# Reordering the opening loads, casts and copies of a graph attention kernel, with more ones matmuls

### Which function is being tuned?

```python
h_all = jnp.einsum('nf,rof->rno', x, W).reshape(r, n, h, d)
h_src = h_all[edge_type, src]
h_dst = h_all[edge_type, dst]
scores = jnp.einsum('ehd,hd->eh', h_src, attn_src) + jnp.einsum('ehd,hd->eh', h_dst, attn_dst)
scores = jnp.where(scores > 0, scores, NEG_SLOPE * scores)
...
out = jax.ops.segment_sum(h_src * w[..., None], dst, num_segments=n)
x = _layernorm(x + out.reshape(n, h * d), axis=-1)
```

### What does the change do?

The loads are dealt anew to the two queues: the first part of W leads ScalarE's queue, x comes as tiles 0 and 1 and then 2 to 4, and the loads of the attention vectors and of the edges are issued after the fourth chunk of W has landed. ScalarE casts chunk 2 of W ahead of the first copy and chunk 3 ahead of the second; tile 0 is handled by itself, with the casts of x for tiles 1 to 3 between its copies, and later casts of x come two copies sooner. The last cast of the score columns follows the copy of tile 5's chunk 2. VectorE's edge test moves from before `low_x(2)` into the loop over the score columns. The index is turned one tile later, and 13 instead of 9 matmuls of ones run first.

```diff
--- before.py
+++ after.py
@@ -47,13 +47,14 @@
 WCOLS = SCOL + 2 * R * H
 PART = MAIN * HD
 EARLY = 6
+FIRST = 2
 XH = 8
 XG = 5
 REC = 4 * GE
 HOTS = 8
 AHEAD = 6
 HB = 4
-WARM = 9
+WARM = 13
 
 OP, OT, OE, OG = 125, 4, 500, 100
 
@@ -295,7 +296,7 @@
         block = ctx.enter_context(nc.Block())
 
         SLOT_STEPS = -(-GROUPS // RING) + 1
-        INDEX_AT, TURN_AT, ENDS_AT = (9, 10), 13, 14
+        INDEX_AT, TURN_AT, ENDS_AT = (10, 11), 13, 14
         cols_of = lambda c: slice(c * HCOLS, (c + 1) * HCOLS) if c < 4 else slice(ACOL, SCOL)
 
         raw_of = lambda c: slice(KT * cols_of(c).start, KT * cols_of(c).stop)
@@ -334,15 +335,17 @@
             def load_W(c):
                 sp.dma_start(Wf[:, raw_of(c)], WT[:, raw_of(c)]).then_inc(w_in[c + 1], 16)
 
-            sp.dma_start(xf[:, 0, 0, :, :].rearrange("p k n -> p (k n)"), xT[0, :, 0, :, :].rearrange("p k n -> p (k n)")).then_inc(xt_in[0], 16)
-            sp.dma_start(Wf[:, 0:HCOLS], WT[:, 0:HCOLS]).then_inc(w_in[0], 16)
-            load_W(1)
-            load_W(3)
+            sp.dma_start(xf[:, 0, 0:FIRST, :, :].rearrange("p j k n -> p (j k n)"), xT[0, :, 0:FIRST, :, :].rearrange("p j k n -> p (j k n)")).then_inc(xt_in[0], 16)
+            sp.dma_start(Wf[:, HCOLS:2 * HCOLS], WT[:, HCOLS:2 * HCOLS]).then_inc(w_in[1], 16)
+            load_W(2)
+            sp.dma_start(xf[:, 0, FIRST:XG, :, :].rearrange("p j k n -> p (j k n)"), xT[0, :, FIRST:XG, :, :].rearrange("p j k n -> p (j k n)")).then_inc(xt_in[1], 16)
+            sp.wait_ge(w_in[4], 16)
+            for a, v in enumerate((attn_src, attn_dst)):
+                sp.dma_start(attn_b[:, a, :], v.rearrange("(o h) d -> o (h d)", o=1).to_broadcast([P, F])).then_inc(attn_in, 16)
             sp.wait_ge(pads, 2)
             load_edges(dstE, dst, dst_in)
             sp.dma_start(nxt[0:SPRAY, :], lanes(dst)[1:SPRAY + 1, 0:2]).then_inc(dst_in, 16)
             sp.dma_start(nxt[SPRAY:FULL, :], dst[FULL * 2 * GE:FULL * 2 * GE + 2].rearrange("(g e) -> g e", g=1)).then_inc(dst_in, 16)
-            sp.dma_start(xf[:, 0, 1:XG, :, :].rearrange("p j k n -> p (j k n)"), xT[0, :, 1:XG, :, :].rearrange("p j k n -> p (j k n)")).then_inc(xt_in[1], 16)
             load_W(4)
             load_xT(1)
             sp.wait_ge(pads, 4)
@@ -794,10 +797,9 @@
 
         @block.scalar
         def _(act):
-            act.dma_start(Wf[:, HCOLS:2 * HCOLS], WT[:, HCOLS:2 * HCOLS]).then_inc(w_in[1], 16)
-            act.dma_start(Wf[:, raw_of(2)], WT[:, raw_of(2)]).then_inc(w_in[3], 16)
-            for a, v in enumerate((attn_src, attn_dst)):
-                act.dma_start(attn_b[:, a, :], v.rearrange("(o h) d -> o (h d)", o=1).to_broadcast([P, F])).then_inc(attn_in, 16)
+            act.dma_start(Wf[:, 0:HCOLS], WT[:, 0:HCOLS]).then_inc(w_in[0], 16)
+            for c in (1, 3):
+                act.dma_start(Wf[:, raw_of(c)], WT[:, raw_of(c)]).then_inc(w_in[c + 1], 16)
 
             def keep_W(c):
                 for k in range(KT):
@@ -805,7 +807,7 @@
                     nc.scalar.copy(WS[0][:, k, cols_of(c)], Wf[:, raw_of(c)].rearrange("p (k n) -> p k n", k=KT)[:, k, :]).then_inc(wt_hi, 1)
 
             def keep_x(n):
-                act.wait_ge(xt_in[0 if n == 0 else n // XG + 1], 16)
+                act.wait_ge(xt_in[0 if n < FIRST else n // XG + 1], 16)
                 if n >= XH:
                     act.wait_ge(h_mm, 4 * (n - XH) + 4)
                     act.wait_ge(sc_mm, n - XH + 1)
@@ -828,23 +830,27 @@
             keep_x(0)
             keep_W(0)
             keep_W(1)
-            for n in range(EARLY):
+            keep_W(2)
+            keep_chunk(0, 0)
+            keep_W(3)
+            keep_x(1)
+            keep_chunk(0, 1)
+            keep_x(2)
+            keep_chunk(0, 2)
+            keep_x(3)
+            keep_chunk(0, 3)
+            for n in range(1, EARLY):
                 keep_chunk(n, 0)
-                if n == 0:
-                    keep_W(2)
+                if n == 1:
+                    keep_W(4)
+                else:
+                    keep_x(n + 2)
                 keep_chunk(n, 1)
-                if n == 0:
-                    keep_W(3)
+                keep_chunk(n, 2)
                 if n == EARLY - 1:
                     act.wait_ge(wsc_made, 18)
                     nc.scalar.copy(WS[0][:, :, SCOL:WCOLS], wsc[:, :, :, :, :].rearrange("p k a r h -> p k (a r h)")).then_inc(ws_hi, 1)
-                keep_chunk(n, 2)
-                if n == 0:
-                    keep_x(1)
                 keep_chunk(n, 3)
-                keep_x(n + 2)
-                if n == 1:
-                    keep_W(4)
             act.wait_ge(edges_ok, 1)
             for n in range(EARLY):
                 keep_tail(n)
@@ -999,11 +1005,6 @@
             for c in range(4):
                 low_W(c)
             low_x(1)
-            dve.wait_ge(dst_in, 5 * 16)
-            v.tensor_tensor(neE[:, 1:2 * GE], dstE[:, 1:2 * GE], dstE[:, 0:2 * GE - 1], ALU.is_lt).then_inc(flag_steps, 1)
-            v.tensor_tensor(bad[:, 0:1], nxt[:, 0:1], dstE[:, 2 * GE - 1:2 * GE], ALU.is_lt).then_inc(flag_steps, 1)
-            dve.wait_ge(flag_steps, 2)
-            v.tensor_reduce(bad[:, 1:2], neE[:, 1:2 * GE], axis=AXX, op=ALU.max).then_inc(flag_steps, 1)
             low_x(2)
             dve.wait_ge(attn_in, 32)
             for c in range(5):
@@ -1013,6 +1014,12 @@
                     products(c, a)
                 for a in range(2):
                     score_columns(c, a)
+                if c == 1:
+                    dve.wait_ge(dst_in, 5 * 16)
+                    v.tensor_tensor(neE[:, 1:2 * GE], dstE[:, 1:2 * GE], dstE[:, 0:2 * GE - 1], ALU.is_lt).then_inc(flag_steps, 1)
+                    v.tensor_tensor(bad[:, 0:1], nxt[:, 0:1], dstE[:, 2 * GE - 1:2 * GE], ALU.is_lt).then_inc(flag_steps, 1)
+                    dve.wait_ge(flag_steps, 2)
+                    v.tensor_reduce(bad[:, 1:2], neE[:, 1:2 * GE], axis=AXX, op=ALU.max).then_inc(flag_steps, 1)
                 low_x(c + 3)
             dve.wait_ge(bad_mm, 1)
             v.tensor_reduce(unsorted[:, :], psX[1][0:1, 256:258], axis=AXX, op=ALU.max).then_inc(flag_steps, 1)
```

### Where does the old version spend its time?

One profiled execution on the slowest core, in us unless ns is written; L12 is line 12 of the kernel. 1 busy time (PEld: TensorE's weight loads), 2 busy tenths in 40 slices (PEclk: granted clock), 3 DMA queues, 4 the chain that ended last, 5 costly groups with the idle time before them and its releaser, 6 DMA issues.

```text
span 718.5 us, 13003 instructions
## 1 busy us (share of the span) xinstructions
PE 555.8 (77%) x2807; PEld 399.6 (56%) x2807; DVE 513.6 (71%) x1450; ACT 351.6 (49%) x1177; POOL 414.2 (58%) x465
## 2 busy tenths in 40 slices
PE   7989999994577878777878777877877777778570
PEld 5978899993244555455555545554554545445340
DVE  5955323111568778978898987898789788788885
ACT  4543445545035455536555546454564554645432
POOL 0000100003777777777777777777777777777792
PEclk9999999997559999999999999999999999999886
DMA  7049879975657766767666666677766777664113
GB/s 238 1 197 351 285 273 302 340 289 160 185 148 191 195 169 173 198 182 197 177 177 195 191 192 178 169 192 187 195 176 172 187 191 195 187 162 116 24 51 128
DMA packets 76258, 134.96 MB, mean 188 GB/s; under 512 B 43752, under 2 KB 51085, under 8 KB 73010
## 3 DMA queue, kind: packets, MB, share of 16 engines
q1 hardware_dynamic: 55908, 77.14, 33.4%
q0 software_dynamic: 19168, 55.52, 30.1%
q10 hardware_dynamic: 1104, 1.47, 0.7%
HBM read 100.97 MB, written 33.11 MB: 187 GB/s over the span
## 4 chain that ended last, share of the span: by engine, by line
POOL 32%; issue 25%; PE 20%; DMA 12%; DVE 6%; POOLq 2%; ACT 1%; SPq 1%; DVEq 0%; ACTq 0%
POOL G L540 32%; PE psH L605 14%; DMA G<-table,idx 8%; PE psE L605 3%; DMA xf<-in_xT 3%; PE psH L755 2%; POOLq L536 2%; DVE M L1322 1%; DVE st L1366 1%; DVE accW L1341 1%; DMA table<-hbuf 0%; ACT xres L942 0%; DVE xlo L974 0%; PE psE L723 0%; DVE mv L1369 0%
## 5 line engine op out<-in xcount | busy, mean ns | idle before, releaser
L540 POOL DMA_INDIRECT G<-table,idx x392 | 375.6, 958 | 203.4 <-issue 112.7
L755 PE MATMUL psH<-M,onehot 128*128 128x264 f32 x880 | 256.3, 421 | 69.2 <-DVE M L1322 68.3
L755 PEld LDWEIGHTS psH<-M,onehot 128*128 128x128 f32 x880 | 165.1, 202 | 119.4 <-issue 54.1
L865 ACT ACTIVATE apart<-iota_f,negslot 128x128 f32<-128x128 f32 x440 | 151.9, 393 | 6.7 <-DMA table<-hbuf 3.0
L1322 DVE TENSOR_TENSOR M<-G,psH 128x528 f32<-128x528 f32 x220 | 151.5, 696 | 0.8 <-PE psH L746 0.8
L1341 DVE TENSOR_TENSOR accW<-psH,accW 128x264 f32 x220 | 94.6, 430 | 34.4 <-PE psH L755 24.7
L873 ACT ACTIVATE onehot<-apart 128x256 f32<-128x256 f32 x220 | 88.2, 401 | 7.0 <-PE psH L755 6.9
L905 ACT COPY ssx<-G 128x16 f32 x220 | 29.9, 204 | 109.1 <-POOLq L531 92.0
L605 PE MATMUL psH<-WSh,xh 128*128 128x448 f32 x200 | 74.5, 373 | 3.2 <-ACT WSh L805 2.0
L825 ACT COPY hbuf<-psH 128x448 f32<-128x448 f32 x92 | 49.1, 536 | 52.8 <-PE psH L605 52.8
L605 PE MATMUL psH<-WSl,xh 128*128 128x448 f32 x200 | 74.4, 372 | 0.3 <-DVE WSl L970 0.2
(11 more groups left out here) (181 smaller groups left out, 569.9 us busy)
## 6 DMA issues: line engine op xcount, KB each, us to landing
table<-hbuf SPq DMA_DIRECT2D x22, 1088.0 KB, 5.9
drow<-dst_d SPq DMA_DIRECT2D x22, 640.0 KB, 6.1
sdw<-sdst_d SPq DMA_DIRECT2D x220, 48.0 KB
typ<-typ_d SPq DMA_DIRECT2D x44, 160.0 KB, 6.0
G<-table,idx POOLq DMA_INDIRECT x392
msk<-mask_d SPq DMA_DIRECT2D x22, 160.0 KB
xres<-in_x SPq DMA_DIRECT2D x6, 512.0 KB
xf<-in_xT SPq DMA_DIRECT2D x4, 640.0 KB, 9.9
```

The costliest lines, as they stand in the source:

```text
L540: nc.gpsimd.indirect_dma_start(G[:, g % RING, t, :], None, table, bass.IndirectOffsetOnAxis(ap=idx[:, g, t:t + 1], axis=0)).then_inc(gath[ ...
L755: mm = nc.tensor.matmul(psP[s % 2][:, 0:ROW], onehot[:, s % HOTS, t, :], M[:, s % MSGS, t, :], start=t == 0, stop=t == T - 1)
L865: a_ = nc.scalar.activation(apart[:, s % 2, t, :], iota_f[:, :], ACT.Abs, bias=negslot[:, s, t:t + 1])
```

### What were the times without the change?

| | |
|---|---|
| median of 3 runs | 719.6 us (718.83 to 721.07) |
| profiled execution, own time | 720.32 us |
| profiled execution, span | 718.5 us |
| mean granted TensorE clock | 0.926 |
| PE busy in the span | 555.8 us (77%) |
| VectorE (DVE) busy | 513.6 us (71%) |
| GpSimd (POOL) busy | 414.2 us (58%) |
| ScalarE (ACT) busy | 351.6 us (49%) |
| first real matmul / last matmul of the table stage ends | 7.21 us / 168.3 us |

### What was expected?

TensorE, working in order, was taken to set the time, so earlier starts move all later stages. 2.4 + 1.5 + 1.1 - 1.0 = 4.0 us off 719.6 us gave 715.6 us, range 713.6 to 718.2.

### What happened to the run time?

The kernel needs nearly the same time, 0.3% less.

| | before | changed |
|---|---|---|
| median of 20 runs | 721.41 us (718.66 to 723.17) | 719.09 us (717.05 to 720.98) |
| profiled execution, own time | 720.32 us | 718.53 us |
| profiled execution, span | 718.5 us | 716.8 us |

The ratio is 0.997, with a 95% interval of 0.9959 to 0.9981: the change gains 0.3%, about 2.3 us (1.4 to 3.0 us), where 4.0 us were predicted. The 20 runs of before centre on 721.41 us, not on the 719.6 us of the three runs that the prediction started from, so the predicted 715.6 us misses by more than the gain alone does.

What follows compares the result with a forecast made beforehand.

Steps and rivals of the forecast that it cites:

- The opening: Start of the kernel: sooner casts of W and x start tile 1 at about 13 us, not 15.42 us; 2.4 us saved.
- The score columns: TensorE's 1.9 us wait for the score columns: columns ready about 2 us sooner, about 1.5 us of it saved.
- The wait for the edge test: After tile 2: TensorE asks at about 23 us, VectorE finishes at about 24 us; a new wait costing about 1 us.
- The index: TensorE's wait for the index near 76 us: turning it one tile later removes the wait, 1.1 us saved.
- The gather moves along unchanged: Gather stage, after the tiles: it starts sooner by the whole 4.0 us and is itself unchanged.
- The strongest way to be slower: Attention loads take 10.3 us, edge test ends near 30.6 us, tile 3 5 us late: about 722 us; slower had 0.06.

### Why was the prediction wrong?

The cause of the small gain: the change lets the attention vectors be loaded only after W has landed, and puts the edge test behind two rounds of products that need them. TensorE therefore stands 3.4 us (3.9 us in a second trace) before the edge test after tile 2, and in two of three such traces then ran at half clock for a while. That takes back what the sooner casts had won. Three variants show it. With the attention loads back on ScalarE's queue behind its parts of W, and nothing else changed in substance (the edge loads left about 1 us sooner, and nothing waited for them), the kernel took 713.18 us beside 718.74 us of the changed kernel and 720.23 us of the kernel before. With the test alone asked for two tiles later it took 716.14 us. With the index alone put back it took 720.14 us, so the reordered opening nets nothing that these runs can tell apart (95% interval: 1.2 us faster to 0.7 us slower), and the later index, worth 1.1 to 1.4 us, is the one part of the gain that they show. The gain itself was 2.3 us over 20 runs of each kernel, and 1.5 us (718.74 us beside 720.23 us) when the changed kernel was run again.

Point by point:

- **The opening, 2.4 us: right.** Tile 1 was to start at about 13 us instead of 15.42 us; it started at 13.09 us, 2.33 us sooner. From 9.00 to 11.20 us the clock was granted at 1.00 and the matmuls came 0.20 us apart, where before it was 0.50 and they came 0.37 us apart. That part is small: with 9 ones matmuls (and the attention loads early) tile 1 started at 13.45 us against 12.98 us with 13. So about 0.5 us is the ones matmuls', and the rest the sooner loads and casts of W and x. The loads that wait for the fourth chunk of W went out at 9.51 us, at the lower end of the estimate of 9.5 to 10 us.
- **The score columns, 1.5 us: the number near, by luck.** The wait of 1.9 us before the tails was to fall by 1.5 us because the columns would be ready about 2 us sooner. It went to nothing, but because TensorE came to the tails later itself. VectorE's last sum for the columns was done at 38.68 us instead of 40.03 us, 1.35 us sooner, in one trace of the changed kernel, and at 40.94 us, later than before, in the other. With the test asked for later TensorE was in time again, and 1.3 us of the wait stood again; with the attention loads early the columns came at 35.35 us and the wait was 0.2 us. So this step failed as well, for the same reason as the next.
- **The wait for the edge test, -1.0 us: the step that failed.** The prediction said that the loads would leave 8 us later but on an emptier queue, with products from about 14 us, the test finished at about 24 us, and TensorE asking for it at about 23 us. TensorE did come at 22.98 us. But the second load, issued at 9.88 us, landed after 6.3 us (7.2 us in the second trace), the products began at 16.22 us (17.12 us), and the test's matmul ran at 26.40 us (27.30 us). Products from about 14 us gave the second load some 4 us to land, for which no row stood, where the two loads had taken 7.0 and 10.3 us in the kernel before. An emptier queue did not make it that short: from 9.88 to 16.19 us the DMA engines moved only 99 GB/s, yet at a busy share of 0.75. What kept them busy was not separated; the edge loads and, from 12.16 us, the last part of W and the next tiles of x were issued behind the attention loads. So the term was -3.4 us, not -1.0 us.
- **What was left out: the clock behind the wait.** The 66 matmuls after the test, most of tiles 3 to 5, took 15.15 us and 16.51 us in two traces of the changed kernel, 13.84 us in a third trace with the same wait of 3.4 us, and 13.59 us where the wait was 0.3 us. The wait thus cost 0.3 to 2.9 us beyond itself: 1.6 us in the first trace, of which about 1.4 us are its eight matmuls at half clock. With that the first pair of traces adds up, from the start to the gather: 2.33 us won in the opening, 1.9 us for the score columns and 1.28 us around the index, less 3.4 us of wait and 1.4 us of half clock, leave 0.7 us, where 4.0 us were predicted.
- **The index, 1.1 us: right.** The stretch from the tails to the gather fell from 129.7 us to 128.5 us, the wait of 1.1 us was gone, and putting the index back cost 1.4 us in the medians.
- **The gather moves along unchanged: right.** From its start to the end of the span the traces have 546.2 us before, 545.2 and 545.6 us in the changed kernel, and 544.5 to 546.1 us in the variants. The 1.0 us between the first two lies within that spread and needs no cause of its own; why executions differ by that much was not tried.
- **The strongest way to be slower** named this very chain, with a landing at 20.4 us and tile 3 five microseconds late. It came about in part: tile 3 started at 26.5 us instead of 25.5 us, and the second load took 6.3 to 7.8 us in the four traces that issue it late, not 10.3 us. It was priced as an extreme, and the likely case was taken too near to its other end.
- **The base.** 719.6 us was the median of three runs, and 20 runs gave 721.41 us. With the measured ratio, 0.997, 719.6 us would have become 717.4 us, inside the stated range; 719.09 us lies outside. Neither repairs the term of the edge test.

The Trainium skill, page "DMA: Bandwidth & Descriptors", section "Rules for kernel authors", advises to issue a DMA early and to wait on it late, so that its fixed cost overlaps. The traces agree: issued at 9.88 us, the second attention load had 3.00 us of its 6.3 us standing in the open as VectorE's idle time, and issued early it had none.

What stays open: in the one trace of the kernel before, the tails start at 42.55 us, sooner than in three traces with the late attention loads (43.11, 45.37 and 43.00 us), while by the medians the opening comes to the same time. Whether the opening of the kernel before varies as well from execution to execution, one trace of it cannot show. Nor was VectorE's test put back in its old place by itself, with the loads late: what the new place alone costs is seen only with the loads early, where TensorE stands 0.3 us for it.

### What carries over to other kernels?

When a load is put behind others to clear the way for them, follow it to its last consumer in program order: here two loads of 128 KB each held up a test that only stands behind them in VectorE's program, and TensorE with it. Price a delayed load by the landing that the trace shows for it (here 7.0 and 10.3 us before, and 6.3 to 7.8 us for the second load once it was late), not by how empty its queue will be. And where TensorE's order has a small matmul that waits for a side calculation, look at whether it can stand later in that order: two tiles later was worth 2.6 us here.

### What did the runs show of the hardware?

- The clock may or may not fall behind the same wait. After a wait of 3.4 us TensorE ran eight matmuls 0.37 us apart in one trace and none in another; after 3.9 us it stayed at half clock (0.50) for 5.7 us.
- The granted clock of the profile can be at odds with the matmuls. With 9 ones matmuls and the attention loads early, the stretch from 9.00 to 11.20 us is listed at 1.00, yet its matmuls of 448 columns start 0.37 us apart, which is 448 columns at 1.2 GHz (they start at 9.09, 9.46 and 9.84 us); in the changed kernel they start 0.20 us apart. The Trainium skill, page "TensorE: Matmul & The Clock Gate", section "Seeing it yourself", warns that clock records of this kind have been seen to be unreliable, and this trace agrees; here the distance between matmul starts is the surer sign.
- The two attention loads copy one row of 1 KB to each of 128 partitions. From 11.20 to 13.00 us they ran beside the edge loads (one of 192 KB, the others of 2 KB or less), and the last part of W and the next tiles of x were issued, at 12.16 and 12.56 us. The DMA engines were 0.77 busy there at 54 GB/s; from 7.20 to 9.00 us, with the loads of W and x, they were at 1.01 and 408 GB/s. Which of the loads keeps the engines busy at so few bytes is not separated:

```profile
7.20:9.00 1.80, 1.41 (x6) 1.06 (x7) 1.62 (x3) 1.08 (x3) 0.00 (x0) 1.00 1.01 408
...
11.20:13.00 1.80, 1.80 (x10) 1.47 (x9) 1.70 (x4) 1.80 (x6) 0.00 (x0) 1.00 0.77 54
```
